# Values and norm transposes one step later in TensorE's order, and one batch's second norm moved into the expert chunks

**Profile.** One profiled execution on the slowest core, in us unless ns is written; L12 is line 12 of the kernel. 1 busy time (PEld: TensorE's weight loads), 2 busy tenths in 40 slices (PEclk: granted clock), 3 DMA queues, 4 the chain that ended last, 5 costly groups with the idle time before them and its releaser, 6 DMA issues. The chain is left out here.

```text
span 165.9 us, 3011 instructions
## 1 busy us (share of the span) xinstructions
PE 157.8 (95%) x818; PEld 124.4 (75%) x818; DVE 142.4 (86%) x391; ACT 132.9 (80%) x251; POOL 48.0 (29%) x60
## 2 busy tenths in 40 slices
PE   7899999998999999899999999999999999999992
PEld 5556688986988876677778877788888888888860
DVE  2798957967898999989689999989999998989842
ACT  3437967898595996899898878899988889988842
POOL 6346066838995202109405800000000000000000
PEclk9999999999999999999999999999999999999999
DMA  5993000000001781049300010188011780010001
GB/s 134 299 424 119 4 0 0 2 4 0 0 0 39 205 276 53 0 143 304 124 0 2 0 63 0 42 267 252 9 65 38 232 296 5 0 65 0 0 4 63
DMA packets 8897, 14.66 MB, mean 88 GB/s; under 512 B 1208, under 2 KB 3664, under 8 KB 8624
## 3 DMA queue, kind: packets, MB, share of 16 engines
q1 hardware_dynamic: 8736, 14.46, 26.6%
q10 hardware_dynamic: 144, 0.00, 0.0%
HBM read 12.63 MB, written 1.84 MB: 87 GB/s over the span
## 5 line engine op out<-in xcount | busy, mean ns | idle before, releaser
L601 ACT ACTIVATE p_sb<-bank,late_sb 128x512 f32<-128x512 f32 x72 | 49.0, 681 | 4.8 <-PE bank L990 4.5
L939 DVE TENSOR_TENSOR t_lo<-pt_sb,t_hi 128x512 fp32r<-128x512 f32 x64 | 43.7, 684 | 2.5 <-ACT t_hi L613 2.4
L613 ACT ACTIVATE t_hi<-pt_sb 128x512 fp32r<-128x512 f32 x64 | 40.2, 628 | 6.2 <-DVE pt_sb L931 5.8
L988 PE MATMUL bank<-t_hi,w_hi 128*128 128x512 f32 x72 | 29.3, 407 | 1.5 <-DVE t_lo L939 1.2
L988 PE MATMUL bank<-h_hi,w_hi 128*128 128x512 f32 x72 | 28.7, 398 | 0.0
L990 PE MATMUL bank<-h_hi,w_lo 128*128 128x512 f32 x72 | 28.3, 393 | 0.0
L990 PE MATMUL bank<-t_hi,w_lo 128*128 128x512 f32 x72 | 28.2, 392 | 0.0
L989 PE MATMUL bank<-t_lo,w_hi 128*128 128x512 f32 x72 | 28.2, 392 | 0.0
L989 PE MATMUL bank<-h_lo,w_hi 128*128 128x512 f32 x72 | 28.1, 391 | 0.0
L931 DVE TENSOR_TENSOR pt_sb<-p_sb,w_sb 128x512 f32<-128x512 f32 x32 | 21.9, 685 | 1.1 <-ACT p_sb L601 0.5
L931 DVE TENSOR_TENSOR pt_sb<-p_sb,wb_even 128x512 f32<-128x512 f32 x32 | 21.9, 684 | 0.5 <-ACT p_sb L601 0.4
(11 more groups left out here) (134 smaller groups left out, 239.2 us busy)
## 6 DMA issues: line engine op xcount, KB each, us to landing
wb_even<-wt_dram SPq DMA_DIRECT2D x16, 256.0 KB, 5.4
w_sb<-wt_dram SPq DMA_DIRECT2D x16, 256.0 KB, 5.3
w_sb<-w SPq DMA_DIRECT2D x2, 1152.0 KB, 8.6
x_sb<-x SPq DMA_DIRECT2D x3, 256.0 KB, 4.9
wt_dram<-wst_t SPq DMA_DIRECT2D x12, 64.0 KB
out<-x_sb SPq DMA_DIRECT2D x3, 256.0 KB, 2.7
early_sb<-early SPq DMA_DIRECT2D x2, 192.0 KB, 3.7
x_sb<-x SPq DMA_DIRECT2D x2, 128.0 KB, 2.2
```

The lines of the kernel that those rows point to most:

```text
L601: act.activation(act_sb[:, K % SL], hid_ps[K % AHEAD][:], ACT.Gelu, bias=b1[:, k // HC, k % HC:k % HC + 1]).then_inc(gelu_ready, 1)
L613: act.activation(t_hi[:, K % SL], src[:, K % SL], ACT.Copy).then_inc(t_hi_ready, 1)
L939: dve.tensor_tensor(t_lo[:, K % SL], src[:, K % SL], full(t_hi[:, K % SL]), ALU.subtract).then_inc(t_lo_ready, 1)
L988: pe.matmul(ps, lhs[0], rhs[0], start=start, stop=False)
```

**Old kernel.**

- time, median of 3 runs: 169.16 us (167.77 to 170.6)
- the profiled execution's own time: 167.82 us
- its span: 165.9 us
- TensorE matmul busy: 157.8 us, 95%
- VectorE busy: 142.4 us, 86%
- ScalarE busy: 132.9 us, 80%
- GpSimd busy: 48.0 us, 29%
- granted TensorE clock, mean: 0.998

**Reference program.**

```python
mod = (_silu(c) @ wmod).reshape(4, 6, 1, -1)
sa, ca, ga, sb, cb, gb = (mod[:, i] for i in range(6))   # ga, gb: magnitude at least 0.25
h = _layernorm(x) * (1 + ca) + sa
x = x + ga * attention(h, Wq, Wk, Wv)                    # softmax over 512 keys, one head
h = _layernorm(x) * (1 + cb) + sb
# router: softmax of h @ router_w + router_b over 8 experts, the two largest kept
# shared expert and 8 routed ones: gelu(h @ w1 + b1) @ w2 + b2, routed ones weighed by token
x = x + gb * (shared + sum_e weight_e * expert_e)
```

**Patch.** On TensorE, the scores of a step now come before the norm transposes of batches 2 and 3 (`n_transposes`), and the values of batch 3 are made behind the second scores and transposes of their step, where VectorE also reads them out. On VectorE, the norm of batch 2 leaves the passage and is done one tile a chunk in chunks 6 to 9. Its transposes, `h2` and logits move from chunks 0 to 10 to chunks 11 to 17. The norm of batch 3 on ScalarE moves from chunks 8 to 11 to chunks 13 to 16, its transposes from 13 to 19, its router from 17 to 26, and the routing of batch 2 starts one chunk later. Waits are set to fit.

```diff
--- before.py
+++ after.py
@@ -46,18 +46,19 @@
     G = 32
     WHOLE, HI, LO = range(3)
     PLAIN = 2
-    H2_LATE = ((B - 2, 0), (B - 1, 13))
-    LOGITS_LATE = ((B - 2, 8), (B - 1, 17))
-    VALUES_AT = {(1, 0): 0, (3, 0): 1, (HB * 2, HT - 1): 2, (U - 2, 0): 3}
+    H2_LATE = ((B - 2, 11), (B - 1, 19))
+    LOGITS_LATE = ((B - 2, 15), (B - 1, 26))
+    VALUES_AT = {(1, 0): 0, (3, 0): 1, (HB * 2, HT - 1): 2, (U - 2, HT - 1): 3}
     ROUTE_ATTENTION = (6, 6, 7)
-    ROUTE_PASSAGE = (2, 4)
+    ROUTE_PASSAGE = 6
     WEIGHTS_LO = ((), (), (0,), (1,), (2,), (3, 4), (5, 6), ())
     STATS2_LAST = 4
-    NORM2_LAST = 8
+    NORM2_LATE = 6
+    NORM2_LAST = 13
     H2_LO_LATE = ((B - 2, 18), (B - 1, 36))
     AHEAD = 4
     ROUTE_STEPS = 18
-    ROUTE_FROM = {1: 1, 21: 2, 36: 3}
+    ROUTE_FROM = {1: 1, 22: 2, 36: 3}
     BIAS_AT = 12
 
     with ExitStack() as ctx:
@@ -889,10 +890,7 @@
                     row_max(HT * u + 1)
                 else:
                     row_sums(u - 2)
-                    route_on(ROUTE_PASSAGE[0])
-                    for t in range(T):
-                        norm2(2, t)
-                    route_on(ROUTE_PASSAGE[1])
+                    route_on(ROUTE_PASSAGE)
                 if u:
                     if not first and 0 < b < B - 1:
                         q_split_lo(b + 1)
@@ -972,6 +970,8 @@
                     if K == when + 2:
                         router_logits(late)
                 next(route, None)
+                if NORM2_LATE <= K < NORM2_LATE + T:
+                    norm2(B - 2, K - NORM2_LATE)
                 for late, when in H2_LO_LATE:
                     if K == when:
                         h2_split_lo(late)
@@ -1099,6 +1099,8 @@
             def router(b):
                 pe.wait_ge(h2_ready, b + 1)
 
+                if b == B - 1:
+                    pe.wait_ge(out_ready, 1)
                 for t in range(T):
                     i = pe.matmul(a_ps[t * G:(t + 1) * G, 0:T * G], router_w, h2[:, b % 2, t * P:(t + 1) * P], start=True, stop=True)
                 i.then_inc(router_mm, 1)
@@ -1128,10 +1130,10 @@
             for u in range(U + 1):
                 b, first = u // HB, u % HB == 0
                 for i in range(HT):
+                    if u < U:
+                        scores(HT * u + i)
                     if i == 0 and first and 0 < b < B - 1:
                         n_transposes(b + 1)
-                    if u < U:
-                        scores(HT * u + i)
                     if u:
                         p_transposes(HT * (u - 1) + i)
                     if i == 0 and not first and b + 1 < B:
@@ -1198,7 +1200,8 @@
 
             def y_transposes(b):
                 pe.wait_ge(y_ready, b + 1)
-                pe.wait_ge(logits_turned, B)
+                pe.wait_ge(h2_ready, B)
+                pe.wait_ge(logits_turned, min(b + B - 1, B))
                 if b:
                     pe.wait_ge(out_ready, b)
                 for t in range(T):
```

**After the run.** Change in run time: +0.84%.

The changed kernel takes 170.44 us (median; before 168.77 us): a ratio of 1.0084, 95% interval 1.0045 to 1.0123. It is slower by about 1.4 us.

A forecast was written before the change was run, and what follows sets the result against it. TensorE, with its unbroken stream of 432 expert products, was taken to set the pace, so only its idle time could change. Minus 0.8 us plus 1 us sums to near zero: 169.3 us, range 167.0 to 171.5.

The forecast's parts named there:

- Attention gains: Attention up to the experts' start: TensorE's waits of 0.30 and 0.78 us shrink; up to 1.1 us, perhaps 0.6 us arriving.
- The norm's move out of the passage: VectorE's passage loses batch 2's 1.67 us norm, each of chunks 6 to 9 gets 0.42 us; 0.2 us gained.
- ScalarE's pile-up: Chunks 13 to 19: batch 2's h2, about 1.4 us, meets the last norm; about 1 us of new TensorE stalls.
- VectorE's router and split work: Chunks 17 and 18: with the pile-up empties four-deep buffers, over 4 us, giving 173 us; slower by over 2%: 0.05.

**Why the time stayed in the range and the sum was too small.**

The changed kernel took 170.44 us, 1.4 us more than before (ratio 1.0084). Forecast were 169.3 us and a sum near zero, from a gain of 0.8 us and a loss of about 1 us. That the time lies inside the range of 167.0 to 171.5 us is partly luck: the gain came out larger than forecast, the loss larger still, and part of the two errors cancelled. Below, a chunk is one of the 72 steps of the expert part, and its `accumulate` is the product that TensorE makes last in it.

- **Attention gains, forecast up to 1.1 us with perhaps 0.6 us arriving.** TensorE's two waits (0.30 and 0.78 us) did vanish, and the experts started 1.09 us earlier, counted from the first values. The first of the two stood before the transposes of batch 2's first norm, not of a second norm, as the forecast called it; its size and place were right. With this order alone the kernel took 0.9 us less (ratio 0.9948), so nearly all of it arrives. The term was set too low: VectorE moved forward with TensorE. Its row maximum of the second scores began 28.80 us after the first values, before 29.88 us, and the 0.67 us read-out of the values now stands behind it.
- **The norm's move out of the passage, forecast 0.2 us gained.** Up to chunk 10 the expert part was 0.95 us shorter, of which 0.70 us is TensorE work that only moved behind: at most 0.25 us. VectorE was busy 20.22 of these 21.12 us. Its first `t_lo` began 0.9 us sooner after the first hidden product (3.69 against 4.61 us), where the forecast had 1.4 us, and it paid the norm back. TensorE still waited 0.80 us at chunk 5, as before.
- **ScalarE's pile-up, forecast about 1 us in chunks 13 to 19.** This is the mis-sized term, and the main cause of the outcome: between the accumulates of chunks 12 and 21 the kernel lost 2.17 us (16.21 us against 14.04 us, with the same amount of TensorE work). ScalarE was busy 15.29 of the 16.21 us. With three quarters of the last norm left out, 2.2 us of ScalarE work, the same stretch took 14.01 us and the kernel fell to a ratio of 0.9961. ScalarE's time there is the kernel's time, nearly one for one. VectorE's router and split work, which the forecast feared behind the pile-up, has a smaller part: ScalarE stood 0.76 us for it ahead of chunk 20, and still 0.72 us with the norm left out, so it is not what the 2.2 us were.
- **Why it was mis-sized.** The forecast set about 1 us against the extra work (1.4 us of `h2`, the scaled second norm, with its rounding, and four tiles of norm) and let it end at chunk 19. There was little in reserve: in chunks 2 to 10 each accumulate began 0.15 to 0.22 us after its `t_lo` had ended, and at chunk 12 about 1.0 us after. And behind the norm come the eviction of batch 0's result, its copy out of PSUM (0.76 us), and the last `h2` (1.4 us), in chunks 20 and 21, before ScalarE has caught up. The longest single step, 2.43 us where 1.37 us is usual, is at chunk 21. With the eviction moved away from there that step was 1.76 us, with the norm cut 1.64 us: both have a part in it.
- **What was not in the forecast.** Chunks 21 to 31 took 0.78 us more, 0.35 us of it the last router's matmuls that moved in. The remaining 0.43 us is spread over the steps to chunks 22, 26, 27 and 31, about 0.1 us each; the step to chunk 29 is 0.34 us longer (1.73 us) and the one to chunk 30 is 0.33 us shorter. With the eviction of batch 0's result, its sum and the last router moved four chunks later, this stretch took 15.31 us instead of 15.83 us, but as several pieces moved at once, that does not tell the causes apart.

The sum by the traces, from the first values to the end: -1.09 us in attention, +2.52 us in the experts, +1.43 us together, which is what the times show. Counted the same way, the kernel with the attention order alone is 0.89 us shorter than before, and the one with the new expert part alone 2.09 us longer.

ScalarE does as much in all as before, 132.9 us, and over the whole span it is less loaded than VectorE, 79% against 84%. The Trainium skill, "ScalarE: Activation LUTs", section "What ACT_TABLE_LOAD costs", gives an ACTIVATE a fixed time of about 186 ns, about 93 ns more for each per-partition pointer operand, and 0.833 ns for each element of a row. By that, an estimate for a 128x128 tile with one pointer is 0.39 us; the trace has 0.39 and 0.40 us for the two operations of a tile. The norm in eight small operations is dear for its elements: a 128x512 rounding takes 0.63 us in the trace, four times the elements for 1.6 times the duration.

**What to carry to other kernels.**

Before work is moved along a chunk loop, add up each engine's load between its new place and the next pieces with fixed places, not over the whole span: an engine that is 80% busy overall was the bottleneck for nine chunks. Look also at how much a ring of buffers holds in reserve where the work arrives: here it was 1.0 us at most, 2.2 us of norm cost 2.2 us, and the lateness ran on into the next fixed piece of work. Where two parts of a change act in different stretches, time each alone: here one gained 0.9 us and the other hid it.

**What was not expected of the hardware.**

In the run profiled after the change TensorE's first matmuls took longer than in the run before, in the same instructions. The 128x4 modulation matmuls took 304 ns (median of 12) against 253 ns, and from the first of them to the first values 10.85 us passed against 9.44 us, with the granted clock shown as 1.00 in both:

```profile
L1108 PE MATMUL bank<-silu_twice,early_sb x12: 169/253/273, 4.8 to 10.2; 128*128 128x4 f32 x12
```

```profile
L1110 PE MATMUL bank<-silu_twice,early_sb x12: 169/304/372, 4.7 to 12.1; 128*128 128x4 f32 x12
```

Kernels with this same start began their first values at 13.87 to 15.57 us in the profiles of this study, so a single pair of spans is uncertain by more than the effect of this change. The two with the old expert part began at 13.87 and 14.28 us, the four with the new one at 15.09 to 15.57 us; no run tells whether the later start belongs to the new program. The times speak against a lasting 1.27 us: they grew by 1.4 us, and 1.43 us arise behind the first values.

In one of these profiles, of the kernel with the new expert part and the old attention order, the clock row shows a slow start. TensorE stood idle for 0.81 us up to 5.15 us and for 0.38 us up to 7.09 us; from 8 to 11 us it was busy throughout at a granted clock of 0.50, the lower of its two levels (1.2 GHz), and then at 1.00:

```profile
8.00:11.00 3.00, 3.00 (x6) 1.19 (x5) 1.37 (x8) 0.59 (x2) 2.05 (x2) 0.50 1.01 418
```

The Trainium skill, "TensorE: Matmul & The Clock Gate", section "What's actually happening", says that the slow matmuls at a kernel's start differ in number from run to run. The clock row shows nothing of it in the profiles before and after the change, and the cause was not tried.

GpSimd's exponentials of the last router, 128x32 elements, took 5.89 us in one instruction in the kernel whose last logits came four chunks later. There they cost 2.67 us of VectorE's time; after the change itself, with the logits ready well ahead of the routing, VectorE did not wait for them.
